# Parameter columns loaded as rows and turned by TensorE; first 1/std on ScalarE and VectorE; a new order on every engine

### What is the reference?

```python
xn = _layernorm(x)
rkv = xn @ W_rkv + b_rkv;  r, k, v = split(rkv);  r = sigmoid(r);  k = exp(k);  kv = k * v
nu = exp(nu_log);  gamma = exp(nu_log + gamma_log) - 1;  lam = exp(-nu)
u1[t] = lam * u1[t-1] + kv[t];   u2[t] = lam * u2[t-1] + k[t]
s = ((u1 + gamma * kv) / (u2 + gamma * k + 1e-6) * r) @ W_o + b_o
xq, xs = _mx_quantize(xn);  wq, ws = _mx_quantize(weight)      # blocks of 32, scale = max|.| / 7.5
g = silu((xq * xs) @ (wq * ws).T + bias)
out = x + s * g
```

### What was edited?

- The seven parameter vectors are loaded as seven rows of 128 values. TensorE turns them into PSUM, and ScalarE copies them to the columns.
- The first step's 1/std no longer comes from GpSimd's power. VectorE makes the variance, ScalarE a rough value by Ln and Exp, and VectorE refines it with one Newton step and makes the shift. ScalarE normalises two blocks of the first step and VectorE the other two. The second and third batch keep GpSimd's power, the last two keep the Newton step on GpSimd.
- Every engine has a new order. SyncE issues the FFN weight first, step 1 second, the first half of step 0 third, then W_rkv, step 2, W_o and step 3. ScalarE scales W_o before its first normalisation. Its switches between the two function tables fall from 12 to 10.
- The drains of the two PSUM pairs are counted by a semaphore for each kind of tile; formerly there was one for each pair of banks. The lists TURNS and TAKEN follow the new order.

```diff
     STAT_BATCHES = [(0, 1), (1, 2), (2, 4), (4, 8), (8, 16)]
+    CHAIN = "DPPLL"
     QUANT_BATCHES = [(0, 1), (1, 2), (2, 4), (4, 8), (8, 12), (12, 16)]
 
-
-    NEWTON_TILES = 16
-    NEWTON_FIRST = next(i for i, (lo, hi) in enumerate(STAT_BATCHES) if (hi - lo) * TPP >= NEWTON_TILES)
-
-    FIRST = 0
+    ACT_TILES = [[0, 1]] + [[0, 1, 2]] * 15
+    POOL_TILES = [[]] + [[3]] * 15
+    DVE_TILES = [[2, 3]] + [[]] * 15
...
-            sp.dma_start(x_all[:, 0, 0:2 * D], x_v[:, 0, 0:2 * D]).then_inc(x_loaded[0], 16)
-            load(1)
-            sp.dma_start(wf_sb[:, :], w_ffn).then_inc(wf_loaded, 16)
-            load(2)
-            load(3)
-            sp.dma_start(wrkv_sb[:, :], w_rkv).then_inc(wrkv_loaded, 16)
-            sp.dma_start(wo_sb[:, :], w_o).then_inc(wo_loaded, 16)
-            for n in range(4, SEQS):
-                load(n)
-            for n in STORES:
...
+            load_wf()
+            load(1)
+            load_first()
+            load_wrkv()
+            load(2)
+            load_wo()
+            load(3)
+            load(4)
...
             constants()
-            inv_std(0)
             inv_std(1)
-            normalise(0)
-            small_constants()
             normalise(1)
             inv_std(2)
-            gamma()
+            small_constants()
             normalise(2)
             quantise(0)
+            normalise(3)
+            dequantise(0)
+            gamma()
             gamma_k(0)
-            normalise(3)
             deviations(3)
             denominator(0)
             inv_std(3)
-            dequantise(0)
+            gamma_k(1)
             normalise(4)
+            quantise(1)
             normalise(5)
-            gamma_k(1)
-            quantise(1)
             normalise(6)
             dequantise(1)
             ratio(0)
+            normalise(7)
+            gamma_k(2, 2)
+            quantise(2, 2)
             denominator(1)
-            normalise(7)
-            quantise(2, 2)
-            gamma_k(2, 2)
             dequantise(2, 2)
             denominator(2, 2)
             quantise(4, 2)
-            gamma_k(4, 2)
             dequantise(4, 2)
+            ratio(1)
             deviations(4)
...
+            def variances(b):
+
+                first, last = STAT_BATCHES[b]
+                lo, hi = tile(first, 0), tile(last, 0)
+                dve.wait_ge(stats_done, last)
+                nc.vector.tensor_scalar(var[:, lo:hi], stats[:, lo:hi, 2], 1.0 / D, EPS_LN, ALU.mult, ALU.add)\
+                    .then_inc(var_dve, 1)
+
+            def inv_std(b):
+
+                lo, hi = (tile(n, 0) for n in STAT_BATCHES[b])
+                i = chain_upto("D", b) - 1
+                dve.wait_ge(rough_ready, chain_upto("LD", b))
+                nc.vector.tensor_tensor(newton[:, lo:hi], var[:, lo:hi], rough[:, lo:hi], ALU.mult).then_inc(newton_dve, 1)
+                dve.wait_ge(newton_dve, 3 * i + 1)
+                nc.vector.scalar_tensor_tensor(newton[:, lo:hi], newton[:, lo:hi], -0.5, rough[:, lo:hi],
+                                               ALU.mult, ALU.mult).then_inc(newton_dve, 1)
+                dve.wait_ge(newton_dve, 3 * i + 2)
+                nc.vector.scalar_tensor_tensor(rstd[:, lo:hi], newton[:, lo:hi], 1.5, rough[:, lo:hi],
+                                               ALU.add, ALU.mult).then_inc(newton_dve, 1)
+                dve.wait_ge(newton_dve, 3 * i + 3)
+                nc.vector.scalar_tensor_tensor(shift[:, lo:hi], stats[:, lo:hi, 1], -1.0, rstd[:, lo:hi],
+                                               ALU.mult, ALU.mult).then_inc(shift_dve, 1)
+
+            def normalise(n):
+
+                wait_shift(dve, n)
+                wait_xn_slot(dve, n)
+                for j in DVE_TILES[n]:
+                    t = tile(n, j)
+                    ins = nc.vector.tensor_scalar(xn[:, n % XN, j * D:(j + 1) * D], x_all[:, n, j * D:(j + 1) * D],
+                                                  rstd[:, t:t + 1], shift[:, t:t + 1], ALU.mult, ALU.add)
+                ins.then_inc(xn_dve, 1)
...
+            ffn_weights()
             statistics(0)
             statistics(1)
-            ffn_weights()
+            variances(0)
             statistics(2)
+            inv_std(0)
             statistics(3)
+            normalise(0)
+            statistics(4)
             block_maxima(0)
+            block_maxima(1)
             block_scales(0)
+            block_scales(1)
             inverse_scales(0)
-            block_maxima(1)
-            statistics(4)
             statistics(5)
             statistics(6)
+            statistics(7)
+            key_values(0)
             decay_column()
-            key_values(0)
-            statistics(7)
+            inverse_scales(1)
             scan_den(0)
+            block_maxima(2)
+            key_values(1)
+            block_scales(2)
             scan_num(0)
+            inverse_scales(2)
             scan_den(1)
+            key_values(2)
+            scan_den(2)
+            receive(0)
             statistics(8)
-            key_values(1)
-            block_scales(1)
-            inverse_scales(1)
-            statistics(9)
-            scan_den(2)
-            key_values(2)
-            block_maxima(2)
-            receive(0)
-            block_scales(2)
-            inverse_scales(2)
-            scan_den(3)
...
             def load_columns():
                 act.dma_start(x_all[:, 0, 2 * D:4 * D], x_v[:, 0, 2 * D:4 * D]).then_inc(x_half, 16)
-                for dst, src in ((nu, nu_log), (gl, gamma_log), (b_oc, b_o), (b_f, b_ffn)):
-                    act.dma_start(dst, src.rearrange("(p a) -> p a", a=1)).then_inc(cols_loaded, 16)
-                with nc.allow_non_contiguous_dma(reason="three columns of 128"):
-                    act.dma_start(cols[:, 0:3], b_rkv.rearrange("(c p) -> p c", p=P)).then_inc(cols_loaded, 16)
+                act.dma_start(rows[0:3, :], b_rkv.rearrange("(c p) -> c p", p=P)).then_inc(rows_loaded, 16)
+                for c, src in ((3, b_o), (4, b_ffn), (5, nu_log), (6, gamma_log)):
+                    act.dma_start(rows[c:c + 1, :], src.rearrange("(a p) -> a p", a=1)).then_inc(rows_loaded, 16)
+
+            def copy_cols():
+                act.wait_ge(rows_turned, 1)
+                nc.scalar.activation(cols[:, :], v_ps[:, 0:7], ACT.Copy).then_inc(cols_ready, 1)
...
             def rough_std(b):
 
                 lo, hi = (tile(n, 0) for n in STAT_BATCHES[b])
-                i = b - NEWTON_FIRST
-                act.wait_ge(var_ready, b + 1)
+                i = chain_upto("LD", b) - 1
+                if CHAIN[b] == "D":
+                    act.wait_ge(var_dve, chain_upto("D", b))
+                else:
+                    act.wait_ge(var_ready, chain_upto("PL", b))
                 nc.scalar.activation(log_var[:, lo:hi], var[:, lo:hi], ACT.Ln).then_inc(log_var_ready, 1)
                 act.wait_ge(log_var_ready, i + 1)
                 nc.scalar.activation(rough[:, lo:hi], log_var[:, lo:hi], ACT.Exp, scale=-0.5).then_inc(rough_ready, 1)
...
+            out_weights()
+            rough_std(0)
             normalise(0)
+            normalise(1)
+            copy_cols()
+            copy_xnT(0)
             copy_wdT()
-            normalise(1)
-            copy_xnT(0)
+            copy_xnT(1)
+            normalise(2)
+            keys(0)
             decays()
-            out_weights()
-            copy_xnT(1)
-            keys(0)
-            normalise(2)
             normalise(3)
-            gamma_diagonal()
             copy_xnT(2)
             keys(1)
+            copy_xnT(3)
             rough_std(3)
-            copy_xnT(3)
+            keys(2)
             logarithm(0)
-            keys(2)
+            keys(3)
+            gamma_diagonal()
             inverse(0)
-            normalise(4)
-            keys(3)
             silu_phase()
             receptance(0)
+            receptance(1)
             copy_xdT(0)
+            normalise(4)
+            receptance(2)
+            gates(0)
+            copy_xnT(4)
             normalise(5)
-            copy_xnT(4)
-            receptance(1)
...
             gates(10)
             exp_phase()
+            keys(12)
             logarithm(8, 2)
-            keys(12)
-            copy_xnT(14)
+            keys(13)
             inverse(8, 2)
             copy_xnT(15)
-            keys(13)
+            copy_xdT(11)
             keys(14)
             logarithm(10, 2)
             keys(15)
             inverse(10, 2)
-            copy_xdT(11)
             silu_phase()
+            gates(11)
+            copy_out(8)
             receptance(13)
             receptance(14)
-            copy_out(8)
             copy_xdT(12)
-            gates(11)
+            receptance(15)
             exp_phase()
             logarithm(12, 2)
             copy_xdT(13)
             inverse(12, 2)
-            silu_phase()
-            receptance(15)
+            logarithm(14)
             copy_xdT(14)
```

(187 more changed lines are left out.)

399 lines of the change are left out of this document (207 added, 192 removed), and 14 rows, old and new, of tables (TAKEN, TURNS).

### What did one profiled run look like?

One profiled execution on the slowest core, in us unless ns is written; L12 is line 12 of the kernel. 1 busy time (PEld: TensorE's weight loads), 2 busy tenths in 40 slices (PEclk: granted clock), 3 DMA queues, 4 the chain that ended last, 5 costly groups with the idle time before them and its releaser, 6 DMA issues.

```text
span 113.8 us, 1629 instructions
## 1 busy us (share of the span) xinstructions
PE 105.2 (92%) x398; PEld 59.0 (52%) x398; DVE 104.8 (92%) x156; ACT 99.8 (88%) x174; POOL 99.8 (88%) x107
## 2 busy tenths in 40 slices
PE   4965898999999999999999999999999999999970
PEld 4933243554574455546546465466455564654550
DVE  0658999999999999999999999999899999999990
ACT  4067899999999999999999999998999999999600
POOL 2485998999999989999988999999999999999710
PEclk9999999999999999999999999999999999999999
DMA  3979970000002000200100202002202022020056
GB/s 68 230 222 376 397 296 2 3 3 0 9 0 92 0 0 0 92 0 0 65 27 0 98 0 92 0 0 95 92 0 92 9 92 92 0 92 0 0 199 261
DMA packets 6168, 8.81 MB, mean 77 GB/s; under 512 B 1552, under 2 KB 2192, under 8 KB 6160
## 3 DMA queue, kind: packets, MB, share of 16 engines
q1 hardware_dynamic: 5040, 8.59, 21.7%
q10 hardware_dynamic: 1120, 0.14, 0.8%
HBM read 4.53 MB, written 4.19 MB: 77 GB/s over the span
## 4 chain that ended last, share of the span: by engine, by line
PE 69%; DVE 10%; DMA 6%; ACT 5%; POOL 3%; issue 2%; ACTq 2%; DVEq 1%; POOLq 0%
PE taken_ps L1018 31%; PE turned_ps L999 10%; PE v_ps L1051 10%; PE so_ps L1073 8%; DMA cols<-in_L_attn_b_rkv_dram 6%; PE num_ps L1059 5%; PE so_ps L1079 4%; DVE gate L566 3%; DVE num_ps L545 2%; ACT xn L752 2%; DVE x_all L571 2%; ACTq L741 2%; DVE mixed L560 1%; POOL rstd L330 1%; DVE num_ps L551 1%
## 5 line engine op out<-in xcount | busy, mean ns | idle before, releaser
L1018 PE MATMUL taken_ps<-xnT,wrkv_sb 128*128 128x512 f32 x64 | 32.7, 600 | 0.5 <-ACT xnT L761 0.3
L752 ACT ACTIVATE xn<-x_all,shift,rstd 128x128 f32<-128x128 f32 x48 | 20.1, 495 | 4.6 <-POOL shift L350 4.5
L398 POOL TENSOR_TENSOR mixed<-mixed,den 128x1024 f32<-128x1024 f32 (+1 forms) x10 | 19.3, 1934 | 1.2 <-DVE mixed L560 0.8
L545 DVE TENSOR_TENSOR_SCAN num_ps<-own_ps,kv 128x512 f32<-128x512 f32 x16 | 19.5, 1220 | 0.2
L392 POOL TENSOR_TENSOR den<-den,gk 128x1024 f32<-128x1024 f32 (+1 forms) x10 | 19.3, 1929 | 0.2
L533 DVE TENSOR_TENSOR_SCAN den<-own_ps,k 128x512 f32<-128x512 f32 x16 | 19.1, 1206 | 0.0
L1051 PE MATMUL v_ps<-xnT,wrkv_sb 128*128 128x512 f32 x32 | 16.3, 592 | 0.0
L497 DVE BATCH_NORM_STATS2 stats<-x_all 128x6 f32<-128x256 f32 x32 | 11.8, 418 | 4.8 <-DMA x_all<-in_L_attn_inputs_dram 4.6
L734 ACT ACT_TABLE_LOAD x12 | 15.4, 1283 | 0.9 <-PEq L1239 0.7
L369 POOL TENSOR_TENSOR q<-xn,inv_scale 128x1024 fp8e4<-128x1024 f32 (+1 forms) x10 | 15.6, 1569 | 0.6 <-issue 0.5
L1018 PE MATMUL taken_ps<-xdT,wdT 128*128 128x512 f32 x32 | 16.0, 593 | 0.0
(11 more groups left out here) (73 smaller groups left out, 186.9 us busy)
## 6 DMA issues: line engine op xcount, KB each, us to landing
out_dram<-x_all SPq DMA_DIRECT2D x16, 256.0 KB, 2.0
x_all<-in_L_attn_inputs_dram SPq DMA_DIRECT2D x15, 256.0 KB, 6.5
wrkv_sb<-in_L_attn_W_rkv_dram SPq DMA_DIRECT2D x1, 192.0 KB, 5.8
x_all<-in_L_attn_inputs_dram SPq DMA_DIRECT2D x1, 128.0 KB, 2.8
x_all<-in_L_attn_inputs_dram ACTq DMA_DIRECT2D x1, 128.0 KB, 2.9
wf_sb<-in_L_ffn_weight_dram SPq DMA_DIRECT2D x1, 64.0 KB, 3.1
wo_sb<-in_L_attn_W_o_dram SPq DMA_DIRECT2D x1, 64.0 KB, 6.2
cols<-in_L_attn_nu_log_dram ACTq DMA_DIRECT2D x1, 0.5 KB, 3.4
```

The lines of the kernel that those rows point to most:

```text
L398: nc.gpsimd.tensor_tensor(ring(mixed, n, m), ring(mixed, n, m), ring(den, n, m), ALU.mult)\
L545: nc.vector.tensor_tensor_scan(num_ps[:, :], lam_ps.to_broadcast([P, W]), kv[:, n % KS, :], 0.0, ALU.mult, ALU.add).then_inc(num_scanned, 1)
L752: ins = nc.scalar.activation(xn[:, n % XN, j * D:(j + 1) * D], x_all[:, n, j * D:(j + 1) * D], ACT.Identity, bias=shift[:, t:t + 1], scale ...
L1018: nc.tensor.matmul(taken_ps[i % 2][:, :], weights, moving, start=True, stop=True).then_inc(filled, 1)
```

### How fast was the old version?

| | before |
|---|---|
| device time, median of 3 runs | 114.83 us (114.47 to 115.13) |
| span of the profiled execution | 113.8 us |
| PE, DVE busy | 105.2 us (92%), 104.8 us (92%) |
| ACT, POOL busy | 99.8 us (88%), 99.8 us (88%) |
| granted TensorE clock | full in every slice |
| chain that ended last | PE 69%, DVE 10%, DMA 6%, ACT 5%, POOL 3% |
| parameter columns | issued from 1.2 us, the last landed at about 9.5 us |
| W_o | issued at 3.52 us by SyncE |
| first turn of a normalised tile on PE | 8.65 us |
| last operation of DVE in the chain | ends at 110.5 us, then a store |

### Faster or slower?

New time over old: 1.0101, so slower.

The changed kernel took 115.86 us (median of 4 runs, 115.79 to 117.15), the kernel before 114.95 us beside it: ratio 1.0101, 95% interval 1.0069 to 1.0132. It is slower by 0.9 us. The figure belongs to that chip: where the experiments ran, the changed kernel took 116.07 us and the kernel before 116.17 us (0.9977, 0.9945 to 1.0009). That this was a second chip is taken from the kernel before, whose fastest of 38 executions there (115.54 us) is slower than the slowest of four here (115.13 us). The changed kernel moved by 0.2 us from one chip to the other, the kernel before by 1.2 us. Executions over 1.5% above the fastest of the same kernel are left out of the medians of the experiments.

What follows compares the result with a forecast made beforehand. The prediction took all four compute engines as nearly full from 20 to 105 us, with VectorE carrying the chain after 97 us. Sum: 114.83 + 1.4 - 1.1 - 0.6 = 114.5 us, range 113.2 to 116.1 us.

Steps and rivals of the forecast that it cites:

- All engines full from 20 us on, VectorE the one to watch: From 20 to 105 us all four compute engines are nearly full; VectorE carries the chain after 97 us and gets more work.
- Plus 1.4 us for VectorE's new work: First step on VectorE: a variance, four small operations at about 0.17 us each and two blocks at about 0.29 us add 1.4 us.
- Minus 1.1 us for the wait on step 2: At the start, step 2's load comes early enough to take back most of VectorE's 1.12 us wait, counted as 1.1 us.
- Quick rows: In the early loads, about 225 GB/s until 8.5 us with the columns' tiny packets; as rows, the parameters go quickly.
- Minus 0.6 us for the lighter ScalarE: ScalarE loses two table loads, 2.6 us; with the other engines full, about a quarter, 0.6 us, reaches the end.
- The way to the other side: Scaling W_o first, landing near 9.2 us, delays the first normalisation about 3 us, giving 116.5 us; slower by over 0.5%: 0.36.

### Why was the prediction wrong?

The forecast was 114.5 us from 114.83, with faster as the likeliest side. The kernel measured 115.86 us and was 1.0% slower; the range of 113.2 to 116.1 us held the time, the direction was missed.

**Main cause.** The changed start makes VectorE begin the real work later, and the engines have next to no slack behind it to win that back. The prediction took the new order of the loads as costing nothing. SyncE loads the FFN weight and step 1 ahead of step 0's first half, VectorE does the weight first and then waits 1.25 us for step 0, and ScalarE's first operation waits for W_o until 6.92 us. The first statistics begin at 5.49 us (3.50 before) and the first normalisation at 8.38 us (6.22 before). On a second chip, with the loads and the start put back, and nothing else, the changed kernel fell from 116.07 to 115.42 us; the changed start put before the old order, with the rows and the moved 1/std kept, raised the time from 115.12 to 115.89 us. So the start costs 0.65 to 0.8 us. In the traces of these two pairs the changed start delays VectorE's first scan, near 15 us, by 0.88 and 0.67 us and the last one, near 103 us, by 0.90 and 0.67 us. The new order from step 1 on costs 0.2 to 0.3 us more, which is hardly clear of noise. Together that is 0.95 us, the size of the measured loss of 0.91 us. On the chip where the kernel was slower no part was run by itself. Its two traces put the delay ahead of the first scan too (14.81 against 14.44 us, and as long as before from there to the last scan), but they understate the loss. If the start and order cost 0.95 us there as well, rows and moved 1/std were worth about nothing on it; that is a subtraction across two chips and is not shown.

**All engines full from 20 us on, VectorE the one to watch: fair for the middle, silent on the start.** From 20 to 95 us VectorE was busy for 73.9 to 74.2 of 75 us, and an insertion that held it for 5.8 us near 47 us made the kernel 7 us longer, a lower clock included. TensorE was busy for 74.75 to 75.00 of the same 75 us, so that VectorE alone is the bound isn't shown. In the first 20 us neither is full, and there the loss arose.

**Plus 1.4 us for VectorE's new work: the size was right, its arrival at the end was not.** The forecast added 1.4 us for a variance, four small operations and two normalised blocks. The five small operations took 0.15 to 0.16 us each and the two blocks 0.65 us together, 1.4 us. But with them added to the kernel that has the rows, the time was 114.63 us against 114.93 us without them, on the second chip. VectorE was idle for about 1 us between 5 and 10 us, waiting for a load and for GpSimd, and 0.7 us of the work went in there. The term should have been near zero. In the changed start the moved 1/std is even a gain: put back on GpSimd, the kernel took 117.60 us instead of 116.07 us, as GpSimd then does two powers of 1.0 us one after the other; in one execution that kept the full clock it took 117.09 us.

**Minus 1.1 us for the wait on step 2: that wait went, and another came.** The forecast took off VectorE's 1.12 us wait for step 2's load. It looked only at the wait that the profile showed and not at which load had become late. Step 0's first half was issued at 0.72 us before and at 1.62 us after, behind 64 KB and 256 KB, and VectorE's first wait beyond the FFN weight is 1.25 us. That load lands at 5.46 us, and the chain that ended last begins with it. This is the step that failed: the order of the loads was in the diff and was priced at nothing, and the changed start cost 0.65 to 0.8 us. The loads, VectorE's order and the scaling of W_o were moved together in those runs; that the load is the main part is read from the trace, where the first statistics begin 0.03 us after it lands.

**Quick rows: right, and larger than thought on one chip.** The load rate from 2.9 to 8.6 us rose from 230 and 222 GB/s to 276 and 322 GB/s, and packets under 512 bytes fell from 1552 to 583. On the second chip the rows alone took the kernel from 116.07 to 114.93 us. In the profile of before the chain that ended last ran through the load of the last columns, from 3.11 to 9.49 us; with the rows it no longer does. The Trainium skill, in "DMA: Bandwidth & Descriptors", Rules for kernel authors, says that a load whose last dimension is strided is lowered to one descriptor for each element; the packets of these two profiles agree, with 969 fewer small ones where 896 values were loaded one by one.

**Minus 0.6 us for the lighter ScalarE: nothing of it is seen.** Two table loads of 1.28 us went, yet ScalarE was merely idler: 24.06 us busy from 70 to 95 us, against 24.61 before, while VectorE had 24.62 and 24.45 of 25 us. The changed order as a whole was the slower one with either start. The two loads were not put back by themselves, so what they alone are worth stays open.

**The way to the other side was named with a wrong size.** The prediction's main rival said that scaling W_o first would hold ScalarE until about 9.2 us and cost nearly 2 us. W_o landed 3.8 us after its issue and not 6.2, so ScalarE took up the logarithm at 7.13 us, 0.15 us after the variance was done. In a trace with the old start the logarithm followed 0.04 us after the variance. By the traces W_o held up the first step by about 0.1 us and the late statistics did the rest; the two were not run apart.

**What stays open.** The kernel before took 114.95 us on one chip and 116.17 us on the other, the changed one 115.86 and 116.07 us. On the second chip a kernel with the start of before waited 2.03 us for step 2 and 2.16 us for the columns, against 1.12 and 1.06 us, and VectorE did 0.8 us less in the first 20 us. That would account for 0.8 of the 1.2 us. The rest is open; the clock may have a part in it, as 5 of the 25 executions on the second chip had a mean granted clock of 0.983 or less and took 116.55 us or more, against 116.11 us for the median of the others.

### What carries over to other kernels?

When one engine is full from some time on, the end is set by when its real work starts and by idle time inside the full stretch. So list, for the diff of a load order, when each engine's first needed tile is issued before and after; work that precedes the critical tile costs its own length only if that tile has already landed. Here, work added to VectorE was free where it still waited for data, and cost its whole length or more where it did not. Parameters that are needed one per partition were better loaded as rows and turned on TensorE on the chip where that was run alone, and the gain can differ from chip to chip, so compare on one chip.

### What did the runs show of the hardware?

Short f32 tensor_scalar operations on VectorE, SBUF to SBUF, could take many times as long beside a busy GpSimd: five of 128x4 took 4.11 us together, from 0.155 us for the shortest to 1.97 us for the longest, and two of 128x128 took 0.52 and 1.24 us, where the changed kernel's start had 0.15 us for one of 128x4 and 0.33 and 0.41 us for two of 128x128. GpSimd had operations of 1.91, 0.45, 1.91 and 1.11 us over that stretch; the longest of the five began at 49.2 us and ended with GpSimd's second one of 1.91 us, at 51.1 us. The Trainium skill, in "SBUF — State Buffer", Who interferes with whom, says that VectorE and GpSimd share one pair of ports, that tensor_scalar can enter a mode that takes it, and that the loser then blocks for the whole instruction; this trace agrees with it. The operations that the kernel itself keeps in the middle, scans and scalar_tensor_tensor, took there what they took elsewhere (scans 1.2 us).

The landing of loads by element differed between two chips: the last column landed at 9.5 us on one and 10.3 us on the other. And a device time was its span plus 1.7 to 1.9 us in all runs with a recorded span, so a profiled span far from the median less 1.8 us comes from an untypical execution.
